# Window attention inside a layer kernel: three f16 products per value block replaced by fp32 products in column quarters

## The chip, the cores and the metric

One core of one Trainium2 chip runs one program that computes the whole layer. The metric is device time in microseconds of one execution. The kernel before takes 1734.52 us, the median of 3 runs (1733.13 to 1738.36).

## The reference

The program takes `x` of 4 x 512 tokens with 128 channels. Two passes of a sink attention with a mixture of experts stand around one layer with two attentions and an MLP. Only the middle layer is touched here. With `B=4, L=512, D=128, H=16, W=128, E=8`, and fp32 throughout:

```python
xn = _ln(x, g1, b1)
attn_out = _swa(xn, Wqkv_a, bqkv_a, Wp_a, bp_a)
ssm_out = _linattn(xn, Wqkv_s, bqkv_s, Wo_s, bo_s)
mixed = (attn_out + ssm_out) @ Wo + bo
x1 = x + mixed

# _swa, per head, for a block r of 128 queries against its own and the block before
scores = einsum('bhnre,bhnse->bhnrs', qb, kc) / sqrt(E)
scores = where(mask, scores, -1e30)         # band: s >= r + 1 and s <= r + W
attn = softmax(scores, axis=-1)
out = einsum('bhnrs,bhnse->bhnre', attn, vc)
```

`_linattn` is a causal linear attention over chunks of 128 tokens, with a numerator and a denominator per head of width 8.

## The kernel before, in words

The stage is the function `window_and_linear`. The tokens are 4 batches of 512, each of 4 blocks of 128. A batch is worked in two parts, written out for each engine; the engines meet in semaphores only. The order of the program on each engine is the order of the work, and one instruction that waits holds all behind it.

`products(b, tail)` makes, from the normalised rows turned to channels, the token rows (z, v of both attentions; `tokens`, `token_rows`), the features of the linear attention (`features`) and the query and key channels, copied four times and split into f16 parts (`channels`, `highs`, `split`). GpSimd forms the outer products (`outers`), and a DMA places the keys (`place`). The tail of the batch before (turning y, merge, projection, addition) is woven in.

`pairs(b, last)` runs over n = 0 to 31, a pair of heads for a block of queries: 8 pairs per block, and 4 blocks. For pair n:
- TensorE: `score(n)` (L1848, L1850) into one of two banks, mask first. It is issued as soon as the exponentials of pair n-2 are there.
- VectorE: `row_max(n)` (L1487), a maximum for each of the two heads.
- ScalarE: `exps(n)` (L1740), two exponentials.
- TensorE: `turn(n)` (L1863), two (block 0) or four fp32 transposes of 128 x 128 into one of two banks `turned`.
- ScalarE: `round_probs(n)` (L1751) copies the bank to f16 `p_high`; VectorE: `part_probs(n)` (L1494) takes the difference to `p_low`.
- TensorE: `mix(n)` (L1878): for each head and key block, three f16 products of probabilities (stationary) with v (9 columns: 8 and a column of ones, which gives the softmax's denominator). The split of v is made once a batch by L1730 and L1473.

With every second pair, but the last of a block, goes a piece of the linear attention: `sum_piece` (L1891, L1892) on TensorE, `multiply` (L1503) and `reduce_piece` (L1510) on VectorE. When a block's pairs are mixed, VectorE divides in `outs` (L1520 to L1526), TensorE turns y (L1794), merges (L1799, L1800) and projects (L1804), ScalarE copies between them (L1698, L1702), VectorE adds (L1451). In the last block VectorE also computes the statistics of the next batch (L1383 to L1411) and normalises its rows (L1415, L1418), TensorE turns them (L1786), ScalarE scales them (L1694), and the next batch's token products begin (L1807).

The inner product of the mix before:

```python
for i, (p, vv) in enumerate(((p_high, va_low), (p_low, va_high), (p_high, va_high))):
    last = pe.matmul(win_out[:, head * AW:(head + 1) * AW], p[:, n % 3, h * nk + j, :], vv[at],
                     start=j == 0 and i == 0, stop=j == nk - 1 and i == 2)
```

Of the kernel before, what the change touches and what calls it, by code (L numbers as in the profile page):

```python
# [1263 lines left out]
def window_and_linear(nc, g, S):  # L1264
# [6 lines left out]
    with ExitStack() as ctx:  # L1271
# [30 lines left out]
        floor = sb("floor", [P, 2 * D])  # L1302
# [11 lines left out]
        va_high = sb("va_high", [P, BPS, AH, AW], F16)  # L1314
        va_low = sb("va_low", [P, BPS, AH, AW], F16)
        p_high = sb("p_high", [P, 3, 4, P], F16)
        p_low = sb("p_low", [P, 3, 4, P], F16)
# [14 lines left out]
        fenced, va_rounded, va_parted, centred = (S("l_" + n) for n in ("fenced", "va_rounded", "va_parted", "centred"))  # L1332
# [3 lines left out]
        p_rounded, p_parted, mixed = (S("l_" + n) for n in ("p_rounded", "p_parted", "mixed"))  # L1336
# [5 lines left out]
        CHAIN, NLINK = 12, BPS  # L1342
# [4 lines left out]
        NEXT_STATS, NEXT_NORM, NEXT_TURN = 29, 31, 32  # L1347

# [12 lines left out]
        def pair_heads(pr):  # L1361

            j, up = pr % 4, pr // 4
            return j, 2 * up, (8 * up + j, 8 * up + 4 + j)

        with nc.Block() as block:
            @block.vector
            def _(dve):
# [45 lines left out]
                def rows_norm(b):  # L1414
                    dve.tensor_tensor(hn[:, :, :], g.x[:, bass.DynSlice(b * BPS, BPS), :],  # L1415
                                      mean[:, :].unsqueeze(2).broadcast_to([P, BPS, D]), ALU.subtract).then_inc(centred, 1)
# [13 lines left out]
                def features(b, blk):  # L1430
# [3 lines left out]
                    dve.tensor_scalar(floor[:, :], z_tok[:, blk % 2, :], LIN_ONE - 1.0, LIN_ONE - 1.0, ALU.add, ALU.max).then_inc(floored, 1)  # L1434
                    dve.wait_ge(exped, b * BPS + blk + 1)
                    dve.wait_ge(floored, b * BPS + blk + 1)
                    dve.scalar_tensor_tensor(feat[:, blk, :], exps_tok[:, blk % 2, :], 1.0, floor[:, :], ALU.min, ALU.add).then_inc(featured, 1)  # L1437
# [15 lines left out]
                def products(b, tail):  # L1453
                    token_rows(b, 0)
                    token_rows(b, 1)
                    split(b, 0)
                    split(b, 1)
# [5 lines left out]
                    split(b, 4)  # L1463
                    if tail is not None:
                        add_proj(tail, BPS - 1)
                    split(b, 5)
# [5 lines left out]
                    dve.wait_ge(va_rounded, b + 1)  # L1472
                    dve.tensor_tensor(va_low[:, :, :, :], vv[:, :, 0], va_high[:, :, :, :], ALU.subtract).then_inc(va_parted, 1)  # L1473

                def pairs(b, last):
                    n_link = [0]

                    def link(ins):
                        n_link[0] += 1
                        ins.then_inc(chain, 1)  # L1480
                        dve.wait_ge(chain, b * CHAIN + n_link[0])

# [7 lines left out]
                    def part_probs(n):  # L1490

                        m = 2 * keys(n // PAIRS)
                        dve.wait_ge(p_rounded, b * NP + n + 1)
                        dve.tensor_tensor(p_low[:, n % 3, 0:m // P, :], turned[n % 2][:, 0:m].rearrange("p (j q) -> p j q", q=P),  # L1494
                                          p_high[:, n % 3, 0:m // P, :], ALU.subtract).then_inc(p_parted, 1)
# [17 lines left out]
                    def outs(blk):  # L1513

                        i = blk % 2
                        dve.wait_ge(mixed, b * NP + (blk + 1) * PAIRS)
                        if blk >= 2:
                            dve.wait_ge(y_turned, b * BPS + blk - 1)
                        a = win_out[:, 0:AH * AW].rearrange("p (h e) -> p h e", e=AW)
                        link(dve.reciprocal(den[:, 0, :], a[:, :, AE]))  # L1520
                        dve.tensor_tensor(yy[:, i, 0, :].rearrange("p (h e) -> p h e", e=AE), a[:, :, 0:AE],
                                          den[:, 0, :].unsqueeze(2).broadcast_to([P, AH, AE]), ALU.mult).then_inc(w_out, 1)
                        dve.wait_ge(s_reduced, b * NM + (blk + 1) * PIECES)
                        link(dve.tensor_scalar(den[:, 1, :], nd[:, i, AE, :], 1e-6, None, ALU.add))
                        link(dve.reciprocal(den[:, 1, :], den[:, 1, :]))
                        dve.tensor_tensor(yy[:, i, 1, :].rearrange("p (h e) -> p h e", e=AE), nd[:, i, 0:AE, :].rearrange("p f h -> p h f"),  # L1526
                                          den[:, 1, :].unsqueeze(2).broadcast_to([P, AH, AE]), ALU.mult).then_inc(l_out, 1)

                    row_max(0)
                    for n in range(NP + 2):  # L1530
# [11 lines left out]
                        if n >= PAIRS + 7 and n < NP and (n - PAIRS - 7) % PAIRS == 0:  # L1542
                            add_proj(b, (n - PAIRS - 7) // PAIRS)
# [4 lines left out]
                    assert n_link[0] == CHAIN, n_link[0]  # L1548

# [18 lines left out]
                pairs(NB - 1, True)  # L1568
                add_proj(NB - 1, BPS - 1)
# [116 lines left out]
            def _(act):  # L1686
# [5 lines left out]
                def scale_rows(b):  # L1692
                    act.wait_ge(x_turned, b + 1)
                    act.activation(xT[:, :], misc[:, :], ACT.Identity, scale=c.col("g1"), bias=c.col("b1")).then_inc(x_ready, 1)  # L1694
# [21 lines left out]
                def products(b, tail):  # L1716
                    token_exps(b, 0)
                    token_exps(b, 1)
                    highs(b, (0, 1))
                    if tail is not None:  # L1720
                        copy_y(tail, BPS - 1)
                    highs(b, (2,))
                    token_exps(b, 2)
                    highs(b, (3,))
                    if tail is not None:
                        copy_m(tail, BPS - 1)
                    highs(b, (4, 5, 6))
                    token_exps(b, 3)
                    highs(b, (7,))
                    act.activation(va_high[:, :, :, :], vv[:, :, 0], ACT.Copy).then_inc(va_rounded, 1)  # L1730

                def pairs(b, last):
# [11 lines left out]
                    def round_probs(n):  # L1744

                        blk = n // PAIRS
                        act.wait_ge(p_turned, b * NP + n + 1)
                        if n >= 3:
                            act.wait_ge(mixed, b * NP + n - 2)
                        m = 2 * keys(blk)  # L1750
                        act.activation(p_high[:, n % 3, 0:m // P, :], turned[n % 2][:, 0:m].rearrange("p (j q) -> p j q", q=P),  # L1751
                                       ACT.Copy).then_inc(p_rounded, 1)

                    for n in range(NP + 1):
                        if n < NP:
                            exps(n)
                        if n >= 1:
                            round_probs(n - 1)
                        m = n - PAIRS - 3
                        if n < NP and m >= 0 and m % PAIRS == 0:  # L1760
                            copy_y(b, m // PAIRS)
                        if n < NP and m >= 0 and m % PAIRS == 2:
# [17 lines left out]
            def _(pe):  # L1780
                pe.wait_ge(ones, 2)

                def turn_rows(b):
                    pe.wait_ge(normed, b + 1)
                    for j in range(BPS):
# [427 lines left out]
```

## Time and profile before

| | us |
|---|---|
| median of the runs | 1734.52 |
| profiled execution | 1738.33 |
| its span | 1736.3 |
| PE busy | 1215.2 (70%) |
| PEld busy | 858.1 (49%) |
| DVE busy | 1176.4 (68%) |
| ACT busy | 813.8 (47%) |
| POOL busy | 698.5 (40%) |

PE is TensorE's products, PEld its weight loads, DVE VectorE, ACT ScalarE, POOL GpSimd. The span is that of the profiled execution from its first to its last instruction. Times of rows count from its start. The stage of the change lies between about 600 and 1000 us. The mean granted clock of TensorE is 0.857 of its full speed over the span. In the rows, a line with x4 stands for four instructions of a kind in a row and the time given is from the first start to the last end; instructions overlap, so the cost of one in a stream is the distance between starts. Square brackets give the idle time of the engine ahead of the row and who ended it.

### The profile page before, as it was taken

The numbers are of one execution on the slowest core, as the hardware profiler recorded it, in microseconds if no ns is written. First come the engines' busy times: TensorE is split into PE (matmuls) and PEld (weight loads), VectorE is DVE, ScalarE is ACT, GpSimd is POOL, SyncE is SP. The second block draws the span as 40 slices with busy tenths as digits, with TensorE's granted clock in tenths as the row PEclk, the third lists the DMA queues.
The fourth block names the chain that finished last, engine by engine and source line by source line (L and its number), as shares of the span: only waits on it lengthen the run. The fifth ranks groups of instructions, "written<-read, shape, count | busy, mean of one in ns | idle before, by whom it ended". The sixth has DMA issues, their size and how long they took to land. (4 is left out here: it accounts for less than half of the span.)

```text
span 1736.3 us, 32903 instructions
## 1 busy us (share of the span) xinstructions
PE 1215.2 (70%) x10609; PEld 858.1 (49%) x10708; DVE 1176.4 (68%) x3034; ACT 813.8 (47%) x1981; POOL 698.5 (40%) x746
## 2 busy tenths in 40 slices
PE   3799989972688526877777855699999982678500
PEld 1465666662366414546464633465666662466400
DVE  4887878867555338788887854888888857655322
ACT  0565656652454215556564632465656652544200
POOL 1614142410477448282734000714142410477475
PEclk9899999995599958888898977899999985699855
DMA  3500000000143601010100000000000000143622
GB/s 105 182 2 2 2 2 2 1 2 25 34 103 96 60 24 31 7 30 9 25 13 13 2 0 1 1 2 1 2 2 2 1 2 25 41 97 98 60 53 65
DMA packets 59902, 53.03 MB, mean 31 GB/s; under 512 B 13426, under 2 KB 51956, under 8 KB 59764
## 3 DMA queue, kind: packets, MB, share of 16 engines
q0 software_dynamic: 10240, 20.99, 7.6%
q1 hardware_dynamic: 47588, 29.16, 5.7%
q8 instruction: 83, 1.36, 0.3%
q10 hardware_dynamic: 1936, 1.07, 0.2%
q14 instruction: 55, 0.45, 0.1%
HBM read 33.36 MB, written 15.73 MB: 28 GB/s over the span
## 5 line engine op out<-in xcount | busy, mean ns | idle before, releaser
L639 ACT ACTIVATE f_probs<-bank,f_neg_max 128x256 f32<-128x256 f32 (+1 forms) x512 | 200.8, 450 | 59.4 <-DVE f_neg_max L493 58.7
L584 POOL TENSOR_TENSOR f_y<-f_raw,f_scale 128x1024 f32<-128x1024 f32 x32 | 60.9, 1903 | 391.3 <-DVE f_scale L529 391.3
L1116 POOL DMA_INDIRECT f_tile_rows<-rows,f_tile_tokens x192 | 184.1, 959 | 51.6 <-issue 50.3
L500 DVE TENSOR_TENSOR f_p_low<-bank,f_p_high 128x512 f16<-128x512 f32 (+1 forms) x256 | 158.0, 617 | 45.8 <-ACT f_p_high L654 44.7
L778 PE MATMUL bank<-const,f_probs 128*128 128x128 f32 x896 | 154.1, 291 | 20.3 <-ACT f_probs L639 20.0
L493 DVE TENSOR_REDUCE f_neg_max<-bank 128x2 f32<-128x512 f32 (+1 forms) x256 | 155.9, 614 | 2.2 <-PE bank L762 2.2
L654 ACT ACTIVATE f_p_high<-bank 128x512 f16<-128x512 f32 (+1 forms) x256 | 140.8, 550 | 34.9 <-PE bank L778 32.3
L1200 DVE COPY f_tile_actT<-bank 128x128 f32<-128x128 f32 x192 | 56.0, 292 | 140.3 <-PE bank L1164 139.0
L797 PE MATMUL bank<-f_v_low,f_p_high 128*128 128x65 f16 x896 | 112.0, 198 | 35.7 <-DVE f_p_low L500 35.5
L1159 PE MATMUL bank<-w_up,f_tile_rowsT 128*128 x384 | 134.8, 435 | 0.0
L1184 ACT ACTIVATE f_tile_rowsT<-bank,col 128x128 f32<-128x128 f32 x192 | 70.6, 368 | 123.7 <-PE bank L1152 121.5
L1740 ACT ACTIVATE l_probs<-bank,l_neg_max 128x256 f32<-128x256 f32 (+1 forms) x256 | 100.5, 450 | 55.1 <-DVE l_neg_max L1487 54.6
L797 PEld LDWEIGHTS bank<-f_v_low,f_p_high 128*128 128x128 f16 x896 | 83.0, 98 | 75.4 <-DVE f_p_low L500 52.1
L778 PEld LDWEIGHTS bank<-const,f_probs 128*128 128x128 f32 x896 | 100.1, 146 | 24.6 <-ACT f_probs L639 24.5
L797 PE MATMUL bank<-f_v_high,f_p_low 128*128 128x65 f16 x896 | 110.7, 197 | 0.0
L797 PE MATMUL bank<-f_v_high,f_p_high 128*128 128x65 f16 x896 | 109.7, 195 | 0.0
L1152 PE MATMUL bank<-const,f_tile_rows 128*128 128x128 f32 x192 | 61.1, 318 | 65.7 <-DMA f_tile_rows<-rows,f_tile_tokens 56.7
L715 PE MATMUL bank<-f_hT,w_qk 128*128 128x512 f32 x160 | 87.8, 632 | 11.9 <-DVE f_rope_b L452 9.6
L1598 POOL TENSOR_TENSOR l_outer<-l_feat,l_vv 128x1152 f32<-128x1152 f32 x16 | 39.7, 2481 | 128.7 <-DVE l_feat L1437 128.7
L568 POOL TENSOR_TENSOR f_k_low<-f_rope_a,f_k_high 128x512 f16<-128x512 f32 x16 | 18.5, 1158 | 181.1 <-ACT f_k_high L625 181.1
L625 ACT ACTIVATE f_q_high<-f_rope_a 128x512 f16<-128x512 f32 x64 | 40.3, 630 | 103.5 <-POOL f_rope_a L576 91.2
L1487 DVE TENSOR_REDUCE l_neg_max<-bank 128x2 f32<-128x512 f32 (+1 forms) x128 | 78.5, 616 | 14.0 <-PE bank L1850 13.9
(298 smaller groups left out, 3695.3 us busy)
## 6 DMA issues: line engine op xcount, KB each, us to landing
expert_rows<-f_tile_y SPq DMA_DIRECT2D x192, 64.0 KB
w_up<-in_L_ffn_W_up SPq DMA_DIRECT2D x2, 2048.0 KB, 12.1
f_tile_rows<-rows,f_tile_tokens POOLq DMA_INDIRECT x192, 2.7
rows<-f_rms_rows SPq DMA_DIRECT2D x8, 256.0 KB, 2.6
l_own_a<-l_dup SPq DMA_DIRECT2D x16, 128.0 KB, 2.4
l_fetched_rows<-expert_rows,l_slots POOLq DMA_INDIRECT x64, 2.5
f_c_rows<-expert_rows,route_slot POOLq DMA_INDIRECT x64, 2.5
out_dram<-x SPq DMA_DIRECT2D x1, 1024.0 KB, 5.1
```

Source lines behind the costliest of these rows:

```text
L493: dve.tensor_reduce(at, scores[n % 4][:, 0:2 * w].rearrange("p (h k) -> p h k", h=2), AX.X, ALU.max, negate=True).then_inc(maxed, 1)
L500: dve.tensor_tensor(p_low[:, n % 2, 0:m // P, :], turned[n % 2][:, 0:m].rearrange("p (j q) -> p j q", q=P), p_high[:, n % 2, 0:m // P, :], ...
L639: last = act.activation(probs[:, n % 2, h, 0:w], scores[n % 4][:, h * w:(h + 1) * w], ACT.Exp, bias=neg[:, blk, col:col + 1])
L654: act.activation(p_high[:, n % 2, 0:m // P, :], turned[n % 2][:, 0:m].rearrange("p (j q) -> p j q", q=P), ACT.Copy).then_inc(p_rounded, 1)
L715: pe.matmul(ba[:, :], g.w_qk[:, ch, :], hT[:, :], start=True, stop=True)
L778: last = pe.transpose(turned[n % 2][:, at:at + P], probs[:, n % 2, h, j * P:(j + 1) * P], ident)
L797: last = pe.matmul(av[:, q * VW:(q + 1) * VW], p[:, n % 2, h * nk + j, :], vv[at], start=j == 0 and i == 0, stop=j == nk - 1 and i == 2)
L1116: pool.indirect_dma_start(out=rows[:, j, :], out_offset=None, in_=g.rows_dram, in_offset=bass.IndirectOffsetOnAxis(ap=idx[:, j:j + 1], axi ...
L1159: pe.matmul(b_up[(r8 - 1) % 2][:, 0:2 * DFF], rowsT[:, (r8 - 1) % 2, :], up, start=True, stop=True).then_inc(upped, 1)
L1184: act.activation(rowsT[:, r8 % 2, :], b_rows[r8 % 2][:, 0:P], ACT.Copy, scale=c.col("ffn_w")).then_inc(x_ready, 1)
L1487: dve.tensor_reduce(neg[:, blk, pr, :], scores[n % 2][:, 0:2 * w].rearrange("p (h k) -> p h k", h=2), AX.X, ALU.max, negate=True).then_inc ...
L1740: last = act.activation(probs[:, n % 2, h, 0:w], scores[n % 2][:, h * w:(h + 1) * w], ACT.Exp, bias=neg[:, blk, pr, h:h + 1])
```

## The change

The probabilities stay fp32. ScalarE copies each turned bank to `probsT`, and both the rounding to f16 and the subtraction on VectorE are gone, as is the split of v. The mix works on two pairs, four heads, at a time. v is the stationary operand with 32 columns, of which 9 belong to the head, and the turned probabilities are streamed, 128 columns. Each head writes to one quarter of the partitions of `win_out`. The order of heads in the pairs changes with it. The result lies with channels on partitions, so ScalarE copies it out (`unload`), four transposes turn it back (`turn_back`) into `misc`, and `outs` reads it there; `outs` of a batch's last block moves into the next batch's `products`. The tail steps are one pair or two later. The rows of the next batch are turned into `sums[0]` instead of `misc`.

```diff
-        floor = sb("floor", [P, 2 * D])
+        floor = hn[:, 0:2, :].rearrange("p i d -> p (i d)")
...
+        probsT = sb("probs_T", [P, 4, 4, P])
+        winT = sb("win_T", [P, SEQ])
...
+            return pr // 2, (2 * (pr % 2), 2 * (pr % 2) + 1)
...
     # VectorE
                     split(b, 0)
+                    if tail is not None:
+                        outs(tail, BPS - 1)
...
-                    dve.wait_ge(va_rounded, b + 1)
-                    dve.tensor_tensor(va_low[:, :, :, :], vv[:, :, 0], va_high[:, :, :, :], ALU.subtract).then_inc(va_parted, 1)
...
-                        if 0 <= n - 1 < NP:
-                            part_probs(n - 1)
...
-                        if n >= PAIRS + 1 and (n - PAIRS - 1) % PAIRS == 0:
-                            outs((n - PAIRS - 1) // PAIRS)
+                        if n >= PAIRS + 3 and (n - PAIRS - 3) % PAIRS == 0:
+                            outs(b, (n - PAIRS - 3) // PAIRS)
...
     # ScalarE
+                    def copy_probs(n):
+                        act.wait_ge(p_turned, b * NP + n + 1)
+                        if n >= 4:
+                            act.wait_ge(mixed, b * NQ + (n - 4) // 2 + 1)
+                        m = 2 * keys(n // PAIRS)
+                        act.activation(probsT[:, n % 4, 0:m // P, :], turned[n % 2][:, 0:m].rearrange("p (j q) -> p j q", q=P),
+                                       ACT.Copy).then_inc((copied_odd if n % 2 else copied_even), 1)
+                    def unload(blk):
+                        act.wait_ge(mixed, b * NQ + (blk + 1) * PAIRS // 2)
+                        act.activation(winT[:, :], win_out[:, :], ACT.Copy).then_inc(unloaded, 1)
...
+                        if n > PAIRS and n % PAIRS == 2:
+                            unload(n // PAIRS - 1)
...
     # TensorE
+                def turn_back(b, blk):
+                    pe.wait_ge(unloaded, b * BPS + blk + 1)
+                    if blk or b:
+                        pe.wait_ge(added, b * BPS + blk)
+                    for q in range(4):
+                        last = pe.transpose(misc[:, q * P:(q + 1) * P], winT[:, q * P:(q + 1) * P], c.ident)
+                    last.then_inc(tokened, 1)
...
+                        for j in range(nk):
+                            rows = vv[:, blk - nk + 1 + j].rearrange("p s h e -> p (s h e)")
+                            for q in range(4):
+                                head = 4 * ck + q
+                                last = pe.matmul(win_out[32 * q:32 * q + 32, ck * P:(ck + 1) * P], rows[:, head * AW:head * AW + 32],
+                                                 probsT[:, (2 * m + q // 2) % 4, q % 2 * nk + j, :], start=j == 0, stop=j == nk - 1)
...
-                        if n >= 2:
-                            mix(n - 2)
+                        if n >= 3 and n % 2:
+                            mix((n - 3) // 2)
```

## Rows read from the trace of the kernel before

**Rows 1.** Stretches: us, busy PE, PEld, DVE, ACT, POOL; clock, DMA.

```profile
695.30:711.70 16.40, 14.54 (x171) 11.50 (x172) 14.16 (x29) 11.13 (x27) 8.51 (x13) 1.00 0.07 18
```

**Rows 2.** Order of time on VectorE, block 2: start, length, engine, line, operation, shapes.

```profile
695.36 0.26 DVE L1520 RECIPROCAL l_den<-bank 128x16 f32<-128x16 f32 x1 [1.29 <-PE bank L1878]
...
696.63 0.68 DVE L1487 TENSOR_REDUCE l_neg_max<-bank 128x2 f32<-128x512 f32 x1
697.23 0.55 DVE L1503 TENSOR_TENSOR l_prod<-bank,l_feat 128x384 f32<-128x384 f32 x1
697.69 0.68 DVE L1494 TENSOR_TENSOR l_p_low<-bank,l_p_high 128x512 f16<-128x512 f32 x1
698.29 0.54 DVE L1510 TENSOR_REDUCE l_num_den<-l_prod 128x48 f32<-128x384 f32 x1
...
711.69 0.26 DVE L1520 RECIPROCAL l_den<-bank 128x16 f32<-128x16 f32 x1 [1.29 <-PE bank L1878]
```

**Rows 3.** Order of time on TensorE, block 2.

```profile
700.36 0.39 PE L1848 MATMUL bank<-const_bf 128*128 128x512 bf16 x1 [0.79 <-ACT l_probs L1740]
...
700.80 0.60 PE L1863 MATMUL bank<-const,l_probs 128*128 128x128 f32 x4
701.24 0.81 PE L1891 MATMUL bank<-l_outer_before,const 128*128 128x384 f32 x2
...
702.53 0.17 PE L1878 MATMUL bank<-l_va_low,l_p_high 128*128 128x9 f16 x1
...
702.83 0.47 PE L1799 MATMUL bank<-l_yT,w_p 128*128 128x128 f32 x2
703.14 0.39 PE L1800 MATMUL bank<-l_yT,w_os 128*128 128x128 f32 x2
703.36 0.38 PE L1848 MATMUL bank<-const_bf 128*128 128x512 bf16 x1
...
705.90 0.47 PE L1804 MATMUL bank<-w_o,l_mT 128*128 128x128 f32 x2
706.20 0.38 PE L1848 MATMUL bank<-const_bf 128*128 128x512 bf16 x1
```

**Rows 4.** Order of time on ScalarE, block 2.

```profile
698.55 0.40 ACT L1698 ACTIVATE l_yT<-bank 128x256 f32<-128x256 f32 x1
...
705.02 0.86 ACT L1740 ACTIVATE l_probs<-bank,l_neg_max 128x256 f32<-128x256 f32 x2
705.79 0.60 ACT L1751 ACTIVATE l_p_high<-bank 128x512 f16<-128x512 f32 x1
```

**Rows 5.** Order of time on VectorE, end of the second batch's products.

```profile
754.16 0.75 DVE L1473 TENSOR_TENSOR l_va_low<-l_vv,l_va_high 128x576 f16<-128x576 f32 x1
```

**Rows 6.** Order of time on TensorE in the first sink attention, halves of the array's rows.

```profile
177.55 0.38 PE L757 MATMUL bank<-const_bf 128*128 128x512 bf16 x1
177.86 0.28 PE L762 MATMUL bank<-f_k_high,f_q_low 64*128 64x256 f16 x2
...
178.42 0.27 PE L762 MATMUL bank<-f_k_high,f_q_high 64*128 64x256 f16 x2
178.62 0.20 PE L797 MATMUL bank<-f_v_low,f_p_high 128*128 128x65 f16 x1
```

**Rows 7.** Order of time on VectorE, block 3: start of the statistics, maximum after them.

```profile
719.59 0.33 DVE L1383 COPY l_newton<-const 128x1 f32<-128x1 f32 x2
...
724.35 0.69 DVE L1487 TENSOR_REDUCE l_neg_max<-bank 128x2 f32<-128x512 f32 x1
```

**Rows 8.** Order of time on TensorE, block 3.

```profile
716.92 0.38 PE L1850 MATMUL bank<-l_own_a,l_dup 128*128 128x256 f16 x2 [1.01 <-ACT l_probs L1740]
...
726.25 0.97 PE L1863 MATMUL bank<-const,l_probs 128*128 128x128 f32 x4 [3.92 <-DVE l_p_low L1494]
...
728.83 1.09 PE L1786 MATMUL bank<-const,l_hn 128*128 128x128 f32 x4 [0.99 <-DVE l_hn L1418]
...
730.79 3.78 PE L1807 MATMUL bank<-w_tok,l_xT 128*128 128x512 f32 x4 [0.56 <-ACT l_xT L1694]
```

More of the change, by code:

```diff
@@ L1463, in products @@
                     split(b, 4)
+                    split(b, 5)
                     if tail is not None:
                         add_proj(tail, BPS - 1)
-                    split(b, 5)
                     features(b, 2)
@@ L1471, in products, with link, outs @@
                     features(b, 3)
-                    dve.wait_ge(va_rounded, b + 1)
-                    dve.tensor_tensor(va_low[:, :, :, :], vv[:, :, 0], va_high[:, :, :, :], ALU.subtract).then_inc(va_parted, 1)
-                def pairs(b, last):
[L1476 to L1481, printed above, removed]
+                n_link = [0]
+                def link(ins):
+                    n_link[0] += 1
+                    ins.then_inc(chain, 1)
+                    dve.wait_ge(chain, n_link[0])
+                def outs(b, blk):
+                    i = blk % 2
+                    dve.wait_ge(tokened, b * BPS + blk + 1)
+                    if blk >= 2:
+                        dve.wait_ge(y_turned, b * BPS + blk - 1)
+                    a = misc[:, :].rearrange("p (h e) -> p h e", e=32)
+                    link(dve.reciprocal(den[:, 0, :], a[:, :, AE]))
+                    dve.tensor_tensor(yy[:, i, 0, :].rearrange("p (h e) -> p h e", e=AE), a[:, :, 0:AE],
+                                      den[:, 0, :].unsqueeze(2).broadcast_to([P, AH, AE]), ALU.mult).then_inc(w_out, 1)
+                    dve.wait_ge(s_reduced, b * NM + (blk + 1) * PIECES)
+                    link(dve.tensor_scalar(den[:, 1, :], nd[:, i, AE, :], 1e-6, None, ALU.add))
+                    link(dve.reciprocal(den[:, 1, :], den[:, 1, :]))
+                    dve.tensor_tensor(yy[:, i, 1, :].rearrange("p (h e) -> p h e", e=AE), nd[:, i, 0:AE, :].rearrange("p f h -> p h f"),
+                                      den[:, 1, :].unsqueeze(2).broadcast_to([P, AH, AE]), ALU.mult).then_inc(l_out, 1)
+                def pairs(b, last):
                     def row_max(n):
@@ L1568, in _ @@
                 pairs(NB - 1, True)
+                outs(NB - 1, BPS - 1)
                 add_proj(NB - 1, BPS - 1)
@@ L1841, in score @@
                         blk, pr = divmod(n, PAIRS)
-                        j, ck, _ = pair_heads(pr)
+                        ck, quarters = pair_heads(pr)
                         if n == 0:
@@ L1848, in score @@
                         pe.matmul(bank[:, 0:2 * w], c.ident_bf, c.first if blk == 0 else c.h("band_x"), start=True, stop=False)
-                        for h in range(2):
-                            last = pe.matmul(bank[:, h * w:(h + 1) * w], dup[:, QA, ck + h, blk * P:(blk + 1) * P],
-                                             own_a[:, j, ck + h, (blk + 1) * P - w:(blk + 1) * P], start=False, stop=h == 1)
+                        for h, j in enumerate(quarters):
+                            last = pe.matmul(bank[:, h * w:(h + 1) * w], dup[:, QA, ck, blk * P:(blk + 1) * P],
+                                             own_a[:, j, ck, (blk + 1) * P - w:(blk + 1) * P], start=False, stop=h == 1)
                         last.then_inc(scored, 1)
```

127 lines of the change are left out of this document (48 added, 79 removed).

## The prediction, made before the changed kernel was run

> **What bounds the kernel now.** The change lies in one stage only, the window and linear attention, four batches of about 91 us of the 1736.3 us span. Inside a batch I read first the table of stretches [rows 1]: in block 2 (16.4 us) VectorE is busy 14.16 us and TensorE 14.54, ScalarE 11.13; no engine is idle for long, and two stand close to the bound. Then the order of time on VectorE [rows 2]: from the reciprocal at 695.36 to that of the next block at 711.69 are 16.33 us for 8 pairs of heads. A pair costs VectorE a maximum (L1487, 0.60 from start to start) and a subtraction (L1494, 0.60), every second pair but the last a product (0.46) and a sum (0.46), and each block one `outs` (695.36 to 696.63, 1.27) ahead of which it waits 1.29 for the last product of the mix. Together 9.6 + 2.8 + 1.3 = 13.7. Then TensorE [rows 3]: scores 0.44 (700.36 to 700.80), four transposes 0.44, the twelve small f16 products of a mix 0.30, a piece of the running sum 1.29 (701.24 to 702.53), merge 0.53, projection 0.30. Per block 8 x 1.18 + 3 x 1.29 + 0.53 + 0.30 + two transposes 0.22 = 14.4, so about 1.9 of 16.33 are waits, such as the 0.79 at 700.36. The waits come round the ring scores, maximum, exponentials, next scores, lengthened by what VectorE does in between. ScalarE has 1.25 a pair (0.77 for two exponentials, 0.48 for the rounding copy) [rows 4], 10 of 16.3.
>
> **What goes.** The 128 subtractions on VectorE; in blocks 1 to 3 that is 8 x 0.60 = 4.8 us a block, so VectorE falls to about 9 of 16.3 and is no bound any more. ScalarE's copy stays: same shape, fp32 written where f16 was. The nearest rows write f16, so I take 0.48 again; were it twice that, ScalarE would stand at 8 x 1.73 + 1.5 = 15.3, still under the block's time. The rounding of v leaves the way to the first maximum of each batch (L1473, 0.75, [rows 5]): 0.7 each, 2.8 in four batches.
>
> **What comes on TensorE.** Scores and transposes keep their counts. The twelve f16 products of 9 columns per pair (0.30) become, per two pairs, 8 fp32 products with 32 weight columns and 128 streamed columns. An fp32 product is two instructions in the trace. The merge shows two such products of 128 columns: L1799 lasts 0.31 to the next start (0.09 of it, I read, the wait for its first weights, since the single projection at 705.90 also takes 0.30), L1800 0.22 [rows 3]. So one costs 0.217 when it has the array alone, and one of its two instructions 0.109, which is the spacing of the fp32 transposes too (0.44 / 4). What it costs in a quarter of the columns no row shows, so from both sides:
> - nothing overlaps: 8 x 0.217 = 1.74;
> - four quarters stream at once, high and low halves alike: 2 x 0.217 = 0.43.
>
> The nearest rows are the scores of the other attention, which use halves of the array's rows [rows 6]: twelve instructions of 256 columns in pairs start 0.11 us apart per pair (177.86 to 178.42 for five pairs), which is the time of one of 256 columns. So parts of the array do work side by side there. But those were issued half, other half, half, other half. Here each product issues high, low on the same quarter before the next quarter. If starts keep the program's order, low 0 waits for high 0, and only low 0 and high 1 run together, then low 1 and high 2: 9 slots of 0.109 for 8 products, 0.98. I take this value, between the ends. The page "TensorE: Matmul & The Clock Gate" of the Trainium skill (Part 3) says matmuls are monotone in start and in end, and gives 2.38 times for three column tiles; that is the rule by which starts keep their order, and the rows agree with the order but do not test it.
>
> Each mix also changes the array's shape twice. Row 177.55 shows the last full 512 column product, 0.21 of streaming, and the first of the halves starts 0.31 later; on the way back 178.42 to 178.62 is 0.20 for 0.11 of streaming. So 0.10 each way, 0.2 a mix [rows 6]. "TensorEngine Tiling (Array Packing)", Tiling Modes, in the Trainium skill says a change of mode drains the engine; that speaks against this change, and the trace agrees with 0.10.
>
> A mix then costs 0.98 + 0.2 = 1.18 for two pairs where 0.60 stood. TensorE per block: 8 x 0.88 = 7.0, sums 3.9, merge, projection and y 1.05, turn back (four transposes) 0.44, four mixes 4.7: 17.1. With VectorE gone from the ring the waits should vanish nearly: the new `outs` waits for transposes issued one pair earlier, its 1.3 us delay the following maximum, while TensorE has over 2 us of work issued. The copy of the mix out of PSUM (0.5 on ScalarE) waits for the mix, and behind it stands the next exponential; TensorE needs that only after a piece of the sum. So block 1 or 2: 17.1 against 16.33, +0.8.
>
> **Block 0** has half the keys and is bound by waits; a mix there is 5 slots, 0.54 + 0.2, where 0.3 stood, so TensorE gains 8 x 0.05 at most in work and VectorE loses some 8 x 0.3. Bounds: 0 and -2.4, I take -1.0.
>
> **Block 3** carries the next batch's statistics on VectorE. Now they run 719.59 to 724.35, 4.8 us, and start 2.7 after the scores (716.92) [rows 7, 8]; free of subtractions they start about 1.4 earlier. TensorE waits meanwhile, until 726.25, and comes back slow (four transposes last 0.97 where they last 0.60 at 700.80 [rows 3]). After them stand on the path: maximum, exponentials, transposes 31, then the mix of pairs 28 and 29, the turning of the rows (728.83 before), then the last mix ahead of the projections of tokens (730.79). By the clock TensorE has there each of these two mixes is 1.2 or 2.3 us against 0.3 to 0.6: they cost 1.5 to 4 together. Won are the 1.4 at the start and 1.2 for two subtractions between the maximum at 724.35 and the turning of the rows, which the mix on TensorE partly covers. Result between -2 and +2: I take 0 for three batches; the last batch has no statistics and gets +0.8.
>
> **Products.** `outs` of the last block moves from before the first token rows, where VectorE waited anyway, to behind the first split: 1.27 more on VectorE in three batches, bounded by 0 (it had waits there) and 1.3, taken 1.0, since the outer products on GpSimd and all later features hang on it. The DMAs that place the keys and the gathers keep their count; they shift with it. After the last batch unload, turn back and two handovers come on the path: 0.6 + 0.44 + 0.5 = 1.5.
>
> **Sum.** Rounding -2.8, outs +3.0, block 0 -4.0, blocks 1 and 2 8 x 0.8 = +6.4, block 3 0 and +0.8, tail +1.5: +4.9. The profiled execution took 1738.3 (span 1736.3 and 2.0 around it), so 1743.2; it is 3.8 above the median of the runs, hence 1739.4, say 1739.5, +0.3%.
>
> **Rivals.**
> All four quarters at once. A mix is 0.43 + 0.2 = 0.63, TensorE per block 12.4 + 2.5 = 14.9, and since it then no longer covers everything I add 0.5 of waits: 15.4, -0.95. Nine such blocks (two in each batch and the last batch's third) -8.6, block 0 -1.5 x 4 = -6, block 3 -2.9 x 3 = -8.7 (its two mixes cost nearly nothing, both VectorE gains count), rounding, outs and tail +1.7: -21.6, 1713. For it: the pairs of [rows 6] overlap fully. Against it: high and low follow on one quarter. It decides from the point where a mix falls under 1.0 us. The Trainium skill's page "TensorEngine Tiling (Array Packing)", Theoretical Speedup, gives up to four times for a dimension of at most 32, which would be this case.
>
> No overlap. A mix is 1.94, TensorE per block 12.4 + 7.8 = 20.2, +3.85. Nine blocks +34.7, block 0 +0.5 x 4, block 3 +3.7 x 3 = +11 (two mixes of 1.9 to 3.7 on the path), the rest +2.2: +50, 1784.5. For it: no row shows fp32 or column parts overlapping, and the streamed operands are four different ones over all 128 partitions, where the halves of [rows 6] read disjoint partitions.
>
> ScalarE becomes the bound because fp32 copies cost twice: over 16.3 with unload and waits, some +10 us. L1698 writes 256 fp32 columns in 0.40 where L1751 writes 512 f16 ones in 0.60 [rows 4], so little speaks for it.
>
> **Chances.** Forecast (partial overlap, 1728 to 1752) 0.44; all at once 0.26; none 0.24; other 0.06. What a measurement of this kernel can tell from no change is 0.3%, 5.2 us. Faster: 0.26, 0.06 of the forecast's and 0.02, 0.34. Same: 0.18 and 0.02, 0.20. Slower: 0.20, 0.24 and 0.02, 0.46. Range 1708 to 1787 takes both rivals in up to their outer parts; the forecast's own is 1728 to 1752.
>
> **What would show it.** In the changed profile the line of the mix: starts of eight products over 0.98 us (forecast), 0.43 or 1.74. From `outs` to `outs` in block 2: 17.1, 15.4 or 20.2 instead of 16.33. VectorE idle over 6 us a block. TensorE's share near 95% in blocks 1 and 2. The 0.1 us gap ahead of and behind each mix. The forecast is wrong if a mix is under 0.8 or over 1.5 us, or if TensorE still waits over 1 us a block.

## The result, and the profile after

The changed kernel takes 1711.19 us, the median of 4 runs (1711.02 to 1712.93); the kernel before took 1736.44 beside it (1733.13 to 1740.18). The ratio is 0.9863, 95% interval 0.9845 to 0.9880: 1.4% faster. The forecast was 1739.5, slower by 0.3%. The time lies where the rival "all four quarters at once" had it, 1713.

The page of the changed kernel: the span, then busy time, share and instructions of each engine, and the two lines of the stage that correspond to [rows 2] and [rows 4] (the maximum and ScalarE's copy).

```profile
span 1709.3 us, 32179 instructions
...
PE 1225.1 (72%) x10323; PEld 841.3 (49%) x10324; DVE 1114.2 (65%) x2902; ACT 819.2 (48%) x1993; POOL 697.2 (41%) x746
...
L1739 ACT ACTIVATE l_probs_T<-bank 128x512 f32<-128x512 f32 (+1 forms) x128 | 70.1, 548 | 34.8 <-PE bank L1871 32.9
...
L1503 DVE TENSOR_REDUCE l_neg_max<-bank 128x2 f32<-128x512 f32 (+1 forms) x128 | 78.5, 619 | 40.8 <-PE bank L1858 39.8
```

The maximum now waits for TensorE's scores, 39.8 of its 40.8 us of idle time; the engine that everybody waits for is named in both lines. Stretches of the changed kernel, read as [rows 1]: us, busy time of TensorE, its weight loads, VectorE, ScalarE, GpSimd, then the granted clock. The first is a stretch of one block's length in the first batch, from block 2 on; the second lies in its block 3, the third right behind that block's last maximum.

```profile
692.30:707.20 14.90, 14.90 (x146) 10.67 (x145) 9.77 (x20) 11.54 (x29) 11.89 (x22) 1.00 0.08 19
707.20:722.40 15.20, 11.54 (x110) 8.15 (x108) 11.07 (x40) 11.18 (x24) 0.00 (x0) 0.97 0.01 2
722.40:729.00 6.60, 6.56 (x46) 4.21 (x47) 1.99 (x5) 2.66 (x5) 0.00 (x0) 0.56 0.00 0
```

Over one block's length VectorE fell from 14.16 us of work in 16.4 [rows 1] to 9.77 in 14.90, and TensorE has no idle time left: 14.90 of 14.90. After the pause in block 3 it works 6.60 us at a granted clock of 0.56, near the lower of its two levels (1.2 of 2.4 GHz).

TensorE of the changed kernel in order of time (start, length, line, shapes, number of instructions, and in brackets how long it was idle before and for what), block 2, to stand beside [rows 3]:

```profile
692.91 0.38 PE L1809 MATMUL bank<-w_o,l_mT 128*128 128x128 f32 x2
...
697.71 0.60 PE L1871 MATMUL bank<-const,l_probs 128*128 128x128 f32 x4
698.24 0.64 PE L1888 MATMUL bank<-l_probs_T,l_vv 128*32 128x128 f32 x16
698.82 0.39 PE L1856 MATMUL bank<-const_bf 128*128 128x512 bf16 x1
...
707.80 0.38 PE L1809 MATMUL bank<-w_o,l_mT 128*128 128x128 f32 x2
```

A block is 14.89 from projection to projection (692.91 to 707.80); before it was 16.33 from `outs` to `outs` [rows 2]. The mix of two pairs, 16 instructions (8 products), takes 0.58 from its start to the next instruction's. The four transposes ahead of it fill 0.44, to 698.15, so 0.09 passes before the mix starts: 0.67 for both together, where the forecast had 1.18 and the rival 0.63. The same place again, with the view cut off at 698.30, 698.40 and 698.50, counts how many of the 16 have begun:

```profile
698.24 0.32 PE L1888 MATMUL bank<-l_probs_T,l_vv 128*32 128x128 f32 x4
...
698.24 0.42 PE L1888 MATMUL bank<-l_probs_T,l_vv 128*32 128x128 f32 x8
...
698.24 0.52 PE L1888 MATMUL bank<-l_probs_T,l_vv 128*32 128x128 f32 x10
```

Four have begun by 698.30, eight by 698.40 (the single records start at .244 to .264, .377 to .397, .486 to .506 and .595 to .615). They come in fours, the second four 0.13 behind the first and the others 0.11 apart, and 0.11 is the time of one instruction of 128 fp32 columns. High and low of one quarter do follow each other, but four quarters run beside one another.

Where the time went, in the second batch, each part from one line to the same line in either trace (first maximum of a block to the first of the next; block 3 up to its last maximum; from there to the next batch's first):

| part | before | after | difference | forecast | rival |
|---|---|---|---|---|---|
| block 0 | 10.38 | 10.02 | -0.4 | -1.0 | -1.5 |
| blocks 1 and 2 | 16.03 + 16.39 | 13.94 + 14.90 | -3.6 | +1.6 | -1.9 |
| block 3 to the last maximum | 18.11 | 17.27 | -0.8 | | |
| from there to the next batch | 29.21 | 27.45 | -1.8 | | |
| the last two together | | | -2.6 | +0.3 | -2.6 |

(The last line takes block 3 and the products together: forecast 0 - 0.7 + 1.0, rival -2.9 + 0.3.) The second batch is not quite the mean: blocks 1 and 2 together gained 3.2, 3.6, 2.9 and 3.6 in the four batches, block 3 with the products 2.8, 2.6 and 3.5 in the three. The three batches went from 91.0, 90.1 and 90.9 us to 84.7, 83.6 and 83.9, the last, to its last addition, from 66.2 to 61.9. That is 19.8 and 4.3, 24.1 together; the stage's first maximum comes 0.8 later (664.64 after 663.83), so 23.3 of the span's 27.0 (1736.3 to 1709.3) are the stage's. The other 3.6 or so lie behind it, in code that did not change. That code, from the stage's last projection to the end, took between 729.5 and 734.7 us in the traces of this document, the kernel before (734.7) and the changed one (731.1) lying near the two ends; so these 3.6 are no gain that the change can claim.

### The profile page after: what moved, and what is told of

Its sections match the earlier page's. It is cut to its first block and busy times, and to the rows that moved or that the text cites. A ratio compares the mean times of both kernels' runs of the same rounds, so it can differ in the third digit from the quotient of the medians.

```text
span 1709.3 us, 32179 instructions
## 1 busy us (share of the span) xinstructions
PE 1225.1 (72%) x10323; PEld 841.3 (49%) x10324; DVE 1114.2 (65%) x2902; ACT 819.2 (48%) x1993; POOL 697.2 (41%) x746
## 5 line engine op out<-in xcount | busy, mean ns | idle before, releaser
L797 PEld LDWEIGHTS bank<-f_v_low,f_p_high 128*128 128x128 f16 x896 | 82.5, 98 | 76.3 <-DVE f_p_low L500 53.0
L1503 DVE TENSOR_REDUCE l_neg_max<-bank 128x2 f32<-128x512 f32 (+1 forms) x128 | 78.5, 619 | 40.8 <-PE bank L1858 39.8
L1739 ACT ACTIVATE l_probs_T<-bank 128x512 f32<-128x512 f32 (+1 forms) x128 | 70.1, 548 | 34.8 <-PE bank L1871 32.9
```

Source lines behind the costliest of these rows:

```text
L797: last = pe.matmul(av[:, q * VW:(q + 1) * VW], p[:, n % 2, h * nk + j, :], vv[at], start=j == 0 and i == 0, stop=j == nk - 1 and i == 2)
L1503: dve.tensor_reduce(neg[:, blk, pr, :], scores[n % 2][:, 0:2 * w].rearrange("p (h k) -> p h k", h=2), AX.X, ALU.max, negate=True).then_inc ...
```

## Experiments

All edits are of the changed kernel except where the kernel before is named. Those of one group ran on one chip beside the kernel before.

### The order in which the quarters are issued

The loops of the mix are swapped, so that each quarter gets its two key blocks (four instructions) in a row, and the next quarter only then.

```diff
-for j in range(nk):
-    for q in range(4):
+for q in range(4):
+    for j in range(nk):
```

> The changed kernel with the two loops of the mix swapped: all key blocks of a head before the next head, so four instructions in a row go to one quarter of the columns. Theory A, each quarter takes its instructions from a queue of its own and the order of the program between quarters does not matter: a mix stays at 0.58 us, block 2 at 14.9 us, the total near 1711. Theory B, starts keep the program's order and only neighbours on different quarters overlap: 13 slots of 0.109, a mix 1.4 to 1.5 us, block 2 at 18.5, the total near 1750. Between them, if the window in which instructions can pass each other is short: about 1.0 us and 1730.

Measured: 1712.32 us (1707.63 to 1713.93), ratio to before 0.9873 (0.9857 to 0.9890). Block 2 took 14.97. TensorE of this kernel, one mix:

```profile
697.01 0.67 PE L1888 MATMUL bank<-l_probs_T,l_vv 128*32 128x128 f32 x16
697.61 0.39 PE L1856 MATMUL bank<-const_bf 128*128 128x512 bf16 x1
```

0.60 from start to start, against 0.58. If starts kept the program's order, quarter 1 could not have begun before the fourth instruction of quarter 0, 0.33 after the first, and the whole would be 13 slots, 1.4 us. So each quarter takes its instructions on its own, and the order between quarters is free.

### The same products in one quarter

As above, with all heads sent to the same columns: `win_out[32 * q:32 * q + 32, ...]` became `win_out[0:32, ...]`. The heads of a chunk overwrite each other, so the window attention's output isn't computed.

> As the run before, and all four heads write to the first quarter of the columns (the mix is then of the last head only, the other quarters are left as they were). If the gain is overlap of quarters: nothing overlaps, a mix is 8 x 0.217 = 1.74 us, block 2 is 20.1 us, the total 1711 + 12 x 5 + 3 = 1775. If what is cheap is the 32 column weight load or the streaming order, and not the overlap: a mix stays under 1 us, and the total under 1735.

Measured: 1770.33 us (1768.91 to 1773.47), ratio 1.0223 (1.0206 to 1.0240), block 2 20.05. TensorE of this kernel:

```profile
702.01 1.93 PE L1888 MATMUL bank<-l_probs_T,l_vv 128*32 128x128 f32 x16
703.87 0.39 PE L1856 MATMUL bank<-const_bf 128*128 128x512 bf16 x1
```

From start to start (702.01 to 703.87) are 1.86: the 16 x 0.109 = 1.74 of no overlap, and 0.12 for its end. Nothing but the place of the output differs from the run before, and it costs 58 us. The overlap is what makes fp32 cheap here, not the 32 columns of weights.

### Twice the products

Each product is issued twice into the same sum (the output is then of doubled values in numerator and denominator).

```diff
 for j in range(nk):
+    for again in range(2):
         for q in range(4):
```

> Each product of the mix issued twice (numerator and denominator both double). Theory A, TensorE alone bounds blocks 1 to 3 and waits for nothing: a mix goes from 0.58 to 1.02, four in a block make +1.75, 12 blocks +21, block 0 +0 to +4, so 1732 to 1736. Theory B, the ring of scores, maximum and exponentials still sets the pace and TensorE has slack: less than half of it, under 1721.

Measured: 1726.48 us (1724.74 to 1730.33), ratio 0.9966 (0.9954 to 0.9977), 14.2 above the first experiment. TensorE of this kernel, one mix:

```profile
698.45 1.08 PE L1889 MATMUL bank<-l_probs_T,l_vv 128*32 128x128 f32 x32
```

The record of the mix is 0.44 longer (1.08 against 0.64) for 16 more instructions, four more steps of 0.109. From first maximum to first maximum block 2 grew by 1.65 to 2.25, about the 4 x 0.44 = 1.76 and in two batches some waits besides; block 3 grew by 1.4, block 1 by only 0.4 to 1.0, block 0 on the whole by nothing. The total of +14 to +15 lies between the two ranges expected: TensorE alone bounds block 2, and blocks 1 and 3 only in part.

### VectorE's subtraction put back

The subtraction of every pair returns to VectorE, with its result unread, and the bank of transposes comes free only behind it, as before the change.

```diff
+if 0 <= n - 1 < NP:
+    part_probs(n - 1)
...
-pe.wait_ge(copied_odd if n % 2 else copied_even, b * NQ + n // 2)
+pe.wait_ge(p_parted, b * NP + n - 1)
```

> The changed kernel with the subtraction back on VectorE for every pair (its result is not used), which also frees the turned bank as in the kernel before. Theory A, VectorE's relief is what lets TensorE run without waits: block 2 goes from 14.9 to 15.5 to 16.3 us, the total to 1722 to 1730. Theory B, the gain is that of TensorE's products, and VectorE was not in the way: within 3 us of 1711.

Measured: 1722.33 us (1718.17 to 1724.04), ratio 0.9935 (0.9918 to 0.9952), about 11 above the changed kernel. Block 2 took 16.47. One stretch of it, read as above, and TensorE with its waits:

```profile
693.00:709.50 16.50, 14.61 (x145) 10.62 (x148) 15.65 (x29) 11.69 (x27) 9.51 (x15) 1.00 0.06 17
```

```profile
700.91 0.38 PE L1868 MATMUL bank<-l_own_a,l_dup 128*128 128x256 f16 x2 [0.63 <-DVE l_high L1511]
...
702.80 0.39 PE L1866 MATMUL bank<-const_bf 128*128 128x512 bf16 x1 [0.50 <-ACT l_probs L1738]
```

VectorE is at 15.65 of 16.50 and TensorE's waits are back: block 2 takes as long as before the change (16.47 and 16.39), so its whole gain of 1.5 hangs on the subtraction and on the later release of the bank that comes with it, which this run does not part. Block 1 lost 0.6 to 1.4, block 3 nothing (-0.1).

### The kernel before without the subtraction

The other way round: the kernel before, with the low part of the probabilities a constant zero and the waits on it moved to ScalarE's copy. Its twelve f16 products stay. What it leaves out is the low half of the probabilities.

```diff
-if 0 <= n - 1 < NP:
-    part_probs(n - 1)
...
-pe.wait_ge(p_parted, b * NP + n + 1)
+pe.wait_ge(p_rounded, b * NP + n + 1)
```

> The kernel before with the subtraction on VectorE left out; its low half of the probabilities is a constant zero, so the mix lacks that part, but issues the same f16 products. Theory A, VectorE's relief carries the gain and the new products only keep it affordable: block 2 falls from 16.3 to 14.4 to 15.0 us (TensorE's own work was 14.4), the total to 1711 to 1718. Theory B, the relief needs the quarters (the ring and its hand-overs set the pace): block 2 stays above 15.8, the total above 1726.

Measured: 1715.95 us (1715.33 to 1716.80) beside 1733.67, ratio 0.9896 (0.9880 to 0.9913). Batches of 86.1, 85.7 and 85.5; block 2 15.37, just above the range expected. The trace has TensorE busy 14.88 of 15.40 there and waiting 0.5 for ScalarE's exponentials; from start to start, as counted in the prediction, its work is 14.4. So VectorE's relief, with the earlier release of the bank, is worth 17.7 us in the old kernel, of the 22 to 25 that the change brings, and about 11 in the new one (the run before). With fp32 in quarters TensorE has 14.9 of work in block 2 and is not held up there. The rest may be that half as many mixes stand between the pairs, each with its own wait, and v's rounding. I have no run that divides these.

### fp32 products without quarters

The kernel before with one fp32 product a head and key block: the probabilities stationary, v streamed in 9 columns, no rounding and no subtraction.

```diff
-for i, (p, vv) in enumerate(((p_high, va_low), (p_low, va_high), (p_high, va_high))):
-    last = pe.matmul(win_out[:, head * AW:(head + 1) * AW], p[:, n % 3, h * nk + j, :], vv[at],
-                     start=j == 0 and i == 0, stop=j == nk - 1 and i == 2)
+last = pe.matmul(win_out[:, head * AW:(head + 1) * AW], p_high[:, n % 3, h * nk + j, :],
+                 vv[:, blk - nk + 1 + j, 0, head, :], start=j == 0, stop=j == nk - 1)
```

> The kernel before with one fp32 product for three f16 ones, probabilities stationary with 128 columns on the whole array, v streamed with 9 columns; no rounding, no subtraction, no column quarters, nothing to turn back. If fp32 weights cost what a full load shows (0.11 us for each of two instructions), a mix of a pair is 0.87 us, block 2 is 18.9 and the total about 1755: then the quarters are needed. If fp32 weights load as fast as f16 ones (0.025), a pair's mix is 0.2 and the block falls under 14.5, the total to 1708, and the quarters buy nothing.

Measured: 1770.89 us (1762.29 to 1775.75), ratio 1.0222 (1.0198 to 1.0247). TensorE and its weight loads in this kernel, the mix of one pair:

```profile
705.00 0.96 PE L1861 MATMUL bank<-l_vv,l_p_high 128*128 128x9 f32 x8
705.81 0.47 PE L1789 MATMUL bank<-w_o,l_mT 128*128 128x128 f32 x2
```

```profile
704.89 0.97 PEld L1861 LDWEIGHTS bank<-l_vv,l_p_high 128*128 128x128 f32 x8
```

0.81 for a pair, 1.62 for two, where the quarters take 0.67. Eight instructions of 9 columns are 0.10 apart, as are the weight loads of 128 x 128 fp32 they wait for; an f16 product of the mix before was 0.30 / 12 = 0.025 [rows 3]. The total is above the 1755 expected. Block 2 took 19.4 and 18.4 in the first and last batch, but 21.2 and 21.3 in the two between, where the granted clock over the block was 0.92 and not 1.00. To keep the low half of the probabilities without the subtraction takes the cheap fp32 product: this way to fp32, with the old operand order, costs more than the subtraction saved.

### Mixes two at a time

To save shape changes, two mixes stand back to back behind every fourth pair, with six buffers for the transposed probabilities.

```diff
-if n >= 3 and n % 2:
+if n >= 5 and n % 4 == 1:
+    mix((n - 5) // 2)
     mix((n - 3) // 2)
```

> The changed kernel with two mixes issued one behind the other, every fourth pair, so that the array changes its shape half as often (six buffers of turned probabilities). If each change costs 0.09 to 0.1 us and TensorE bounds the blocks: 4 changes fewer per block, block 2 from 14.9 to 14.5, the total 1706 to 1708. If the lump of 1.1 us disturbs the ring: block 2 at 14.9 or more, the total 1711 or more.

Measured: 1713.05 us (1712.07 to 1714.52), ratio 0.9878 (0.9861 to 0.9894): nothing won. The two mixes take 1.01 from start to start (701.43 to 702.44) instead of 2 x 0.58, and one gap of 0.09 less, so 0.24 is saved twice a block. But block 2 took 14.94, and a wait stands where none was; TensorE of this kernel:

```profile
705.16 0.39 PE L1864 MATMUL bank<-const_bf 128*128 128x512 bf16 x1 [0.36 <-ACT l_probs L1737]
```

The ring scores, maximum, exponentials, next scores stands right behind TensorE at 14.9 a block. Work taken from TensorE there turns into waiting for ScalarE.

### Statistics earlier in block 3

The next batch's statistics and normalisation stand right behind the last maximum, ahead of the last multiplication and sum.

```diff
-NEXT_STATS, NEXT_NORM, NEXT_TURN = 29, 31, 32
+NEXT_STATS, NEXT_NORM, NEXT_TURN = 30, 30, 32
```

> The changed kernel with the next batch's statistics on VectorE one pair later, behind the last maximum, and the rows' normalisation right behind them, ahead of the last product of the linear part. If the 3.7 us in which TensorE waits in block 3 are on the path: the token products start about 1.1 us earlier in three batches, the total 1707 to 1709. If the path there is VectorE's chain of statistics itself: 1711 to 1713.

Measured: 1712.98 us (1712.30 to 1715.09), ratio 0.9878 (0.9861 to 0.9894), batches of 84.8, 85.2 and 85.3: not faster. TensorE of this kernel in block 3:

```profile
724.04 1.11 PE L1782 MATMUL bank<-const,l_hn 128*128 128x128 f32 x4 [3.78 <-DVE l_hn L1418]
...
726.53 3.35 PE L1811 MATMUL bank<-w_tok,l_xT 128*128 128x512 f32 x4
```

and the same place in the changed kernel:

```profile
718.36 0.39 PE L1805 MATMUL bank<-l_yT,w_os 128*128 128x128 f32 x2
...
722.44 1.09 PE L1871 MATMUL bank<-const,l_probs 128*128 128x128 f32 x4 [3.69 <-ACT l_probs L1729]
723.46 1.08 PE L1888 MATMUL bank<-l_probs_T,l_vv 128*32 128x128 f32 x16
724.47 1.12 PE L1783 MATMUL bank<-const,l_hn 128*128 128x128 f32 x4
725.94 1.08 PE L1888 MATMUL bank<-l_probs_T,l_vv 128*32 128x128 f32 x16
726.96 2.58 PE L1812 MATMUL bank<-w_tok,l_xT 128*128 128x512 f32 x4
```

TensorE pauses 3.7 us for the statistics in either, and what follows is slow: the four transposes take 1.02 to the next start against 0.53 in block 2, a mix 1.01 against 0.58. The four long products of the token rows took 3.35 here and 2.58 there. Counted from the block's first maximum they start 0.75 earlier, and lose that again by being slow. The next block 0 is longer too, 10.15 to 10.47 against 9.35 to 10.02: the low clock lasts to 6.4 to 7.1 us after its first maximum, in the changed kernel to 4.5 to 6.2. Whether the clock is what took the gain back is what the next runs bear on.

### The changed kernel again

Run beside the next three, as their measure.

> The changed kernel unchanged, as the measure for the three runs beside it: 1711, within 0.15%.

Measured: 1711.04 us (1709.45 to 1715.11) beside 1733.72, ratio 0.9875 (0.9860 to 0.9891); batches of 83.7, 83.9 and 84.9.

### Unread products in the pause

14 bf16 products of 512 columns, whose result nobody reads, stand in TensorE's order behind the last merge, where it waits for block 3's probabilities and the statistics.

```diff
+def keep_warm(bank, sem, value, times):
+    pe.wait_ge(sem, value)
+    for _ in range(times):
+        pe.matmul(bank[:, :], c.ident_bf, c.h("band_x"), start=True, stop=True)
...
+if n == NEXT_TURN - 2 and not is_last:
+    keep_warm(sums[0], multiplied, b * NM + NM - 1, 14)
```

> The changed kernel with 14 products of 512 columns that nothing reads, in the 3.7 us in which TensorE waits for the statistics of the next batch. In the changed kernel the granted clock is 0.56 for the 6.6 us behind that gap. If the slow clock costs there: turn, mixes, row turns and token products take about half, 2 to 3 us less in each of three batches, 1703 to 1706. If TensorE's work behind the gap is not on the path (VectorE's normalisation is), or the products overrun the gap: 1709 to 1713.

Measured: 1706.01 us (1705.65 to 1708.65), ratio 0.9845 (0.9832 to 0.9858); batches of 82.6, all three. This is the fastest version and beats both kernels, the changed one by 5.0 us or 0.3%. TensorE of this kernel, and the two stretches again:

```profile
716.25 2.97 PE L1789 MATMUL bank<-const_bf 128*128 128x512 bf16 x13
719.90 0.63 PE L1876 MATMUL bank<-const,l_probs 128*128 128x128 f32 x4 [0.68 <-ACT l_probs L1729]
...
722.17 0.64 PE L1893 MATMUL bank<-l_probs_T,l_vv 128*32 128x128 f32 x16
722.88 1.98 PE L1817 MATMUL bank<-w_tok,l_xT 128*128 128x512 f32 x4
```

```profile
716.00:722.40 6.40, 5.42 (x49) 3.03 (x53) 4.23 (x13) 4.68 (x9) 0.00 (x0) 1.00 0.00 1
722.40:729.00 6.60, 5.53 (x31) 2.48 (x24) 3.77 (x12) 4.08 (x7) 0.00 (x0) 1.00 0.00 0
```

The pause shrinks from 3.69 to 0.68, the clock over the next 6.60 us stays at 1.00 where it was 0.56, transposes and mix keep their length of block 2, and the four long products take 1.98 instead of 2.58. The work itself is the same; only the pause was filled. The gain lies where it should: from a block 3's last maximum to the next batch's first it takes 26.4 in all three batches, where the run beside it has 27.5, 27.9 and 28.8.

### Unread products in the products as well

10 more behind the last channel product, where TensorE waits ahead of block 0.

```diff
 channels(b, (7,))
+keep_warm(scores[0], t_biased, b * BPS + 1, 10)
```

> As warm_gap, and 10 more such products behind the last channel product of each batch, where TensorE waits 4.6 us for the placed keys and the first pairs then run at clock 0.50. If block 0 is bound by TensorE's slow start: another 1 us in each of four batches, 1699 to 1703. If it is bound by the ring and by VectorE: as warm_gap within 1.5 us.

Measured: 1707.07 us (1704.99 to 1710.15), ratio 0.9848 (0.9833 to 0.9862); batches of 82.6, 82.5 and 82.5. No gain over the run before. But it doesn't test block 0 with a fast TensorE, for the products didn't bring the clock back. The first pairs of the second batch, in the run before and in this one:

```profile
745.70:750.50 4.80, 4.71 (x19) 3.21 (x20) 2.20 (x5) 2.78 (x11) 4.64 (x5) 0.54 0.00 0
```

```profile
747.80:752.60 4.80, 4.74 (x19) 3.22 (x20) 2.19 (x5) 2.77 (x11) 4.64 (x5) 0.53 0.00 0
```

Only the four score products ahead of the last wait ran faster. What a fast start would bring, the eight batches of the changed kernel's two traces suggest: block 0 took 9.35 where the clock was back at 1.00 within 4.5 or 4.6 us of its first maximum, 9.70 at 5.5, and 9.90 to 10.15 at 5.9 to 6.4. Blocks 0 and 1 together took 23.8 to 24.1 all the same, since block 1 was longer (14.5) behind the short ones, so little of it reaches the total.

### Both, with the earlier statistics

> As warm_both, with the statistics one pair later as in late_stats, the gap's products then behind the last mix but one. If late_stats gained 0.75 us at the token products and lost it again to the clock: 1697 to 1701. If VectorE's chain sets the time: as warm_both within 1.5 us.

Measured: 1706.34 us (1703.06 to 1708.76), ratio 0.9841 (0.9827 to 0.9854), batches of 82.4. The earlier statistics still bring 0.1 to 0.2 a batch at most. So the slow clock behind the pause was not all that took their 0.75 back; what else stands there is open.

## Why the prediction was wrong

The direction was wrong, and one step made it so.

**The mix, the step that failed.** "If starts keep the program's order, low 0 waits for high 0, and only low 0 and high 1 run together ... 9 slots of 0.109 for 8 products, 0.98." With the two shape changes 1.18; measured 0.58 + 0.09 = 0.67. The starts come in fours 0.11 apart, in either order of the program. The reading behind the step was [rows 6], where halves that were issued in turn overlapped in pairs; those rows fit both "own queues" and "order kept", and I took the second. The mix was under 0.8, the bound given for the forecast being wrong. At 0.51 too much for each of four mixes it put 2.0 us on a block, and with that alone 17.1 becomes 15.1.

The order rule I leaned on is "TensorE: Matmul & The Clock Gate", Part 3, of the Trainium skill, by which matmuls start in program order. Across column quarters these runs show otherwise: with the quarters issued one after another, a mix took 0.60, not the 1.4 of 13 slots that order would cost. The same part of the Trainium skill gives 2.38 times for three column tiles, and "TensorEngine Tiling (Array Packing)", Theoretical Speedup, of the Trainium skill gives up to 4 times for a dimension of at most 32. Measured here are 4.0 (16 starts in four steps of 0.11, where one quarter takes 16 steps), and with the ends 3.1 (0.60 against 1.86).

**The shape change** was sized right at 0.1 each way: 0.09 ahead of the mix, and 0.58 from start to end where four steps are 0.44 and the rest, 0.14, is the way back. The Trainium skill, "TensorEngine Tiling (Array Packing)", Tiling Modes, says that a change of mode drains the engine; the gaps here agree in kind, and spoke against the change by only 0.2 a mix.

**TensorE per block without the mix** held: 12.4 + 4 x 0.67 = 15.1 against 14.89 measured.

**The waits.** For the forecast "the waits should vanish nearly" was right: there are none in block 2. The rival's 0.5 was too much by 0.5, and blocks 1 and 2 together came out 3.6 faster, not 1.9. Of the surplus of 1.7, 1.0 is this; the rest is block 1, which took 13.94 against block 2's 14.90. TensorE has less to do there: between its first maximum and block 2's stand three mixes and not four, and no merge and no projection, as those of block 0 fall behind it. The prediction took blocks 1 and 2 as one kind. Of VectorE, "falls to about 9 of 16.3" was 9.77. The sign "idle over 6 us a block" missed, at 5.1, as the block itself became shorter.

**ScalarE's copy** in fp32 costs what the f16 one did: 0.60 for 512 columns, as in [rows 4]. That rival fell with it.

**Block 0** was put at -1.0 and came to -0.4 in the second batch and -0.35 to -0.7 in all. Half the keys don't free it from either engine: with the subtraction back it took 10.05 to 10.55 and in the kernel before without it 9.5 to 9.6, so VectorE's relief is most of the gain; doubled products cost it nothing; and its length follows the moment at which the clock comes back, as told above. In the second batch the clock came back 5.7 us after the first maximum before the change and 6.2 after it, which took part of the gain; where both kernels had it back at 4.5, block 0 went from 10.05 to 9.35. The prediction had no term for that. No run holds the clock still there, so the cause stays in part open.

**Block 3 and products.** The forecast's 0, with +0.3 around it, was wrong in part by the same mis-sized mix: two mixes of a slow TensorE cost 1.0 each, not 1.2 to 2.3. The -2.6 is the rival's -2.9 + 0.3. That it meets it is luck in part, for the experiments don't bear out its reason, the two VectorE gains: with the subtraction back, block 3 lost nothing up to its last maximum, and the stretch behind it changed by -0.6, +1.2 and +1.5. The kernel before without the subtraction, which keeps v's rounding and the old place of outs, gained 0.4 up to the last maximum and 1.1 to 2.4 behind it. So the relief has a part in the -1.8 behind it, but the size of each part (relief, v's rounding, outs moved, the clock) no run gives.

**The sum.** Forecast +4.9, measured -27.0 in the span. Of the miss of 32, the nine blocks of kinds 1 and 2 make 21 (forecast 9 x 0.8 = +7.2, measured -14.0 over the four batches), block 3 with the products 10 (forecast 3 x 0.3 = +0.9, measured -8.8); block 0, nearer to nothing than forecast (-1.8 and not -4.0), takes 2 back, and the rest, 3 to 4, lies behind the stage. The rival's total, 1713, is closer than its parts: it had the nine blocks at -8.6 where they gave -14.0 and block 0 at -6 where it gave -1.8, two misses that nearly cancel. Its mix of 0.63 was right, its nearness in the total partly luck.

**The chances.** The rival that came out had 0.26 against the forecast's 0.44, with one question between them, which no row could answer. The clean evidence for it, full overlap in pairs, was a row, and that against it a reading. It should have had at least as much.

## What to carry to other kernels

Where small fp32 products with at most 32 weight columns stand in fours, give each a quarter of the array's columns: here the four cost one, in either of the two orders tried, and the price was about 0.1 us at each change of shape. When an engine is relieved, time the block by the next one and by the ring behind it: here VectorE's 4.8 us a block bought 1.5, after which TensorE was full and ScalarE's exponentials stood right behind it. And where TensorE pauses for microseconds ahead of a critical stretch, look at the granted clock behind the pause; unread products in the pause gave back 0.3% of the whole kernel.

## What the runs showed of the hardware

- Four column quarters worked fully beside one another in fp32, with four different streamed operands over all 128 partitions: 0.109 for four instructions of 128 columns. No sharing of the way to the array shows; doubling them cost four more steps of 0.109, as much again.
- Program order between quarters didn't bind starts: a mix took 0.58 and 0.60 in the two orders, and 1.86 with all of it in one quarter.
- Stationary fp32 of 128 columns with 9 streamed cost 0.10 an instruction, the distance of its weight loads, four times the 0.025 of f16.
- After a pause of 3.7 us the granted clock over the next 6.6 us was 0.56; with the pause filled it was 1.00, and the batches came out equal within 0.1 us instead of within 1.2.
- Ten more such products, behind which TensorE still waited 2.4 and 2.9 us, did not bring the clock back for the work behind those waits: 0.53 over its first 4.8 us, against 0.54 without them.
